# The scale's and the shift's columns as TensorE products of one moving column

## The edit

TensorE forms both columns itself: the stationary side is a 128 x 128 block of the part of wmod, no longer transposed on the host, and the moving side is one column of silu(c). There are 2 x 2 such products for each part. Those of the scale stand between the two stretches of idle products at the start; those of the shift are a new stage `sa` behind `proj` 0 0. The stage `wbias` moves one place back, behind `proj` 0 1. VectorE's sums (two for each part) go away, it reads the columns from PSUM, and `wc` 1 (the query weights) stands ahead of `SA`. The row of silu(c) is still made, since a later stage reads it.

```diff
--- before.py
+++ after.py
@@ -100,7 +100,7 @@
 ]
 
 PE_ORDER = [
-    ("XT", 0, 0), ("wmean", 0), ("XT", 0, 1), ("wmean", 1), ("proj", 0, 0), ("wbias",), ("proj", 0, 1),
+    ("XT", 0, 0), ("wmean", 0), ("XT", 0, 1), ("wmean", 1), ("proj", 0, 0), ("sa",), ("proj", 0, 1), ("wbias",),
     ("proj", 0, 2), ("XT", 1), ("XT", 2), ("proj", 1, 0), ("proj", 1, 1), ("XT", 3), ("proj", 1, 2), ("KT", 0),
     ("proj", 2, 0), ("proj", 2, 1), ("QT", 0), ("proj", 2, 2), ("garow",), ("S", 0, 0, 0), ("S", 0, 1, 0),
     ("KT", 1), ("QT", 1), ("proj", 3, 0), ("S", 1, 0, 0), ("S", 1, 0, 1), ("proj", 3, 1), ("T", 0, 0),
@@ -140,7 +140,7 @@
 ]
 
 DVE_ORDER = [
-    ("stats", 0), ("wc", 0), ("SA",), ("wc", 1), ("scales", 0), ("stats", 1), ("silu",), ("scales", 1),
+    ("stats", 0), ("wc", 0), ("wc", 1), ("SA",), ("scales", 0), ("stats", 1), ("silu",), ("scales", 1),
     ("consts",), ("stats", 2), ("queries", 0), ("srow",), ("ropeQ", 0), ("scales", 2), ("queries", 1),
     ("KT", 0), ("stats", 3), ("QT", 0), ("ropeQ", 1), ("queries", 2), ("S", 0, 0, 0), ("QT", 1), ("S", 0, 1, 0),
     ("KT", 1), ("S", 1, 0, 0), ("ropeQ", 2), ("scales", 3), ("ga",), ("S", 1, 0, 1), ("queries", 3),
@@ -205,6 +205,8 @@
         turn_banks = (banks[0], banks[1]), (banks[2], banks[7])
 
         s_row_ps = banks[3][:, 0:D]
+
+        ca_ps, sa_ps = banks[6][:, D:D + KD], banks[3][:, D:D + KD]
         y_banks = [(banks[5], banks[6]), (banks[3], banks[7])]
 
         last_banks = banks[7], banks[4]
@@ -274,9 +276,8 @@
         idle, ones = keep("idle", [P, P]), keep("ones", [P, P])
         bv_rows, bv_col, wo_sum = keep("bv_rows", [P, P]), keep("bv_col", [P, 1]), keep("wo_sum", [P, D])
         brow = keep("brow", [P, QKV])
-        products = [brow[:, k * D:(k + 1) * D] for k in range(KD)]
         c_cols, c_exp, c_sig, c_rec, s_cols = (keep(n, [P, KD]) for n in ("c_cols", "c_exp", "c_sig", "c_rec", "s_cols"))
-        mod_cols, modA_cols = keep("mod_cols", [P, 6, KD]), keep("modA_cols", [P, len(MOD_A), KD])
+        mod_cols = keep("mod_cols", [P, 6, KD])
         gb_size, s_row = keep("gb_size", [P, KD]), keep("s_row", [P, D])
         stats, mv = keep("stats", [P, GROUP, 6]), keep("mv", [P, CHUNKS + SLOTS, GROUP, 2])
         r1, r2 = keep("r1", [P, GROUP]), keep("r2", [P, GROUP])
@@ -300,6 +301,7 @@
         l_mask, l_wgt, l_bgt, l_b1, l_b2 = (sem(n) for n in ("l_mask", "l_wgt", "l_bgt", "l_b1", "l_b2"))
         l_raw = [sem(f"l_raw{i}") for i in range(RAW_RING)]
         s_gT, s_out, l_g = sem("s_gT"), sem("s_out"), [sem(f"l_g{e}") for e in range(E)]
+        dve_silu, pe_ca, pe_sa = sem("dve_silu"), sem("pe_ca"), sem("pe_sa")
         pe_srow, l_wga, pe_wmean, pe_wbias = sem("pe_srow"), sem("l_wga"), sem("pe_wmean"), sem("pe_wbias")
         pe_garow, pe_cvrow, pe_proj = sem("pe_garow"), sem("pe_cvrow"), sem("pe_proj")
         pe_KT, pe_QT, pe_S, pe_T, pe_PV = sem("pe_KT"), sem("pe_QT"), sem("pe_S"), sem("pe_T"), sem("pe_PV")
@@ -500,6 +502,15 @@
                         elif f == FT - 1:
                             last.then_inc(pe_tail, 1)
 
+                def columns(to, weights_, loaded):
+
+                    pe.wait_ge(loaded, 16)
+                    for j in range(KD):
+                        for k in range(KD):
+                            last = nc.tensor.matmul(to[:, j:j + 1], weights_[:, k, j * P:(j + 1) * P], s_cols[:, k:k + 1],
+                                                    start=(k == 0), stop=(k == KD - 1))
+                    return last
+
                 def fill(times):
 
                     for n in range(times):
@@ -507,6 +518,8 @@
 
                 pe.wait_ge(dve_idle, 1)
                 fill(FIRST_FILL)
+                pe.wait_ge(dve_silu, 1)
+                columns(ca_ps, wmodA_raw[:, MOD_A[CA] * KD:(MOD_A[CA] + 1) * KD, :], l_ca).then_inc(pe_ca, 1)
                 pe.wait_ge(dve_idle, 2)
                 for k in range(KD):
                     pe.wait_ge(dve_diag, k + 1)
@@ -530,6 +543,8 @@
                             pe.wait_ge(l_wq, 16)
                             pe.wait_ge(dve_caq, 1)
                             rows_times(bank[:, KV:QKV], caq_rows, w_q).then_inc(pe_wmean, 1)
+                    elif kind == "sa":
+                        columns(sa_ps, wmodA_raw[:, MOD_A[SA] * KD:(MOD_A[SA] + 1) * KD, :], l_sa).then_inc(pe_sa, 1)
                     elif kind == "wbias":
                         pe.wait_ge(dve_sa, 1)
                         pe.wait_ge(l_wq, 16)
@@ -879,11 +894,8 @@
                     nc.vector.tensor_copy(s_rows[:], s_cols[:].unsqueeze(2).broadcast_to([P, KD, P])).then_inc(dve_srows, 1)
 
                 def shift_columns():
-
-                    dve.wait_ge(l_sa, 16)
-                    sa = modA_cols[:, MOD_A[SA], :]
-                    columns_of(SA, sa, wmodA_raw, MOD_A[SA], s_row_ps, products)
-                    nc.vector.tensor_copy(sa_rows[:], sa.unsqueeze(2).broadcast_to([P, KD, P])).then_inc(dve_sa, 1)
+                    dve.wait_ge(pe_sa, 1)
+                    nc.vector.tensor_copy(sa_rows[:], sa_ps.unsqueeze(2).broadcast_to([P, KD, P])).then_inc(dve_sa, 1)
 
                 def centred_weights(n):
                     if n == 0:
@@ -1106,19 +1118,17 @@
                 dve.wait_ge(act_c, 1)
                 step(nc.vector.tensor_scalar_add(c_sig[:], c_exp[:], 1.0))
                 step(nc.vector.reciprocal(c_rec[:], c_sig[:]))
-                step(nc.vector.tensor_tensor(s_cols[:], c_cols[:], c_rec[:], ALU.mult))
+                nc.vector.tensor_tensor(s_cols[:], c_cols[:], c_rec[:], ALU.mult).then_inc(dve_silu, 1)
+                dve.wait_ge(dve_silu, 1)
                 dve.wait_ge(pool_ident, 2)
                 for k in range(KD):
                     nc.vector.tensor_scalar(s_diag[:, k, :], ident_sb[:], s_cols[:, k:k + 1], None, ALU.mult).then_inc(dve_diag, 1)
-                dve.wait_ge(pe_srow, 1)
-                dve.wait_ge(l_ca, 16)
-                ca = modA_cols[:, MOD_A[CA], :]
-                columns_of(CA, ca, wmodA_raw, MOD_A[CA], s_row_ps, products)
-                nc.vector.tensor_scalar(ca_rows[:], ca.unsqueeze(2).broadcast_to([P, KD, P]), 1.0, 1.0 / D,
+                dve.wait_ge(pe_ca, 1)
+                nc.vector.tensor_scalar(ca_rows[:], ca_ps.unsqueeze(2).broadcast_to([P, KD, P]), 1.0, 1.0 / D,
                                         ALU.add, ALU.mult).then_inc(dve_modA, 1)
-                nc.vector.tensor_scalar_add(mod_cols[:, CA, :], ca, 1.0)
-                nc.vector.tensor_scalar(mod_cols[:, CAQ, :], ca, 1.0, SCALE, ALU.add, ALU.mult)
-                nc.vector.tensor_scalar(caq_rows[:], ca.unsqueeze(2).broadcast_to([P, KD, P]), 1.0, SCALE / D,
+                nc.vector.tensor_scalar_add(mod_cols[:, CA, :], ca_ps, 1.0)
+                nc.vector.tensor_scalar(mod_cols[:, CAQ, :], ca_ps, 1.0, SCALE, ALU.add, ALU.mult)
+                nc.vector.tensor_scalar(caq_rows[:], ca_ps.unsqueeze(2).broadcast_to([P, KD, P]), 1.0, SCALE / D,
                                         ALU.add, ALU.mult).then_inc(dve_caq, 1)
                 for kind, *where in DVE_ORDER:
                     if kind == "stats":
@@ -1136,6 +1146,7 @@
                     elif kind == "SA":
                         shift_columns()
                     elif kind == "srow":
+                        dve.wait_ge(pe_srow, 1)
                         nc.vector.tensor_copy(s_row[:], s_row_ps).then_inc(dve_srow, 1)
                     elif kind == "silu":
                         silu_rows()
@@ -1323,7 +1334,7 @@
         "w": np.stack([w1, w2], axis=2),
         "b1": A(L0_ffn_b1).reshape(TILES, P).T,
         "b2": A(L0_ffn_b2).reshape(E, KD, P).transpose(2, 0, 1),
-        "wmodA": np.stack([by_partition(mod[part].T) for part in ("sa", "ca")]),
+        "wmodA": np.stack([by_partition(mod[part]) for part in ("sa", "ca")]),
         "wmodB": by_partition(np.concatenate([mod["sb"], mod["cb"], mod["gb"]], axis=1).T),
         "wga": by_partition(mod["ga"]),
     }
```

## The computation

```python
mod = (_silu(L0_c) @ L0_wmod).reshape(L0_c.shape[0], 6, 1, -1)
sa, ca, ga, sb, cb, gb = (mod[:, n] for n in range(6))
...
h = _layernorm(x, axis=-1) * (1 + ca) + sa      # x is 2 x 2048 x 256
x = x + ga * attention(h, Wq, Wk, Wv, Wo)       # two query heads, one head of keys and values, rope, causal
h = _layernorm(x, axis=-1) * (1 + cb) + sb
x = x + gb * mixture(h)                         # 8 experts, 256 -> 1024 -> 256, weighted by a gate
```

## Where the time went without the edit

| | |
|---|---|
| time, median of 3 runs | 268.59 us (268.32 to 306.9) |
| the profiled execution | 268.2 us, span of its slowest core 266.5 us |
| spans of the 8 cores | 265.4 to 266.5 us |
| busy, share of the span | TensorE 98%, weight loads 82%, VectorE 71%, ScalarE 51%, GpSimd 51% |
| chain that ended last | TensorE 94%, DMA 3%, VectorE 1%, issue 1% |

### Its profile

One profiled execution on the slowest core, in us unless ns is written; L12 is line 12 of the kernel. 1 busy time (PEld: TensorE's weight loads), 2 busy tenths in 40 slices (PEclk: granted clock), 3 DMA queues, 4 the chain that ended last, 5 costly groups with the idle time before them and its releaser, 6 DMA issues.

```text
span 266.5 us, 3906 instructions; the slowest of 8 cores (265.4 to 266.5 us)
## 1 busy us (share of the span) xinstructions
PE 260.7 (98%) x1344; PEld 219.6 (82%) x1347; DVE 188.5 (71%) x415; ACT 137.0 (51%) x261; POOL 137.2 (51%) x109
## 2 busy tenths in 40 slices
PE   8899999999999999999999999999999999999994
PEld 8777667788899999988888888888888888888884
DVE  2898988988479846987588468647838746845745
ACT  2264557387786476745353544445353544444350
POOL 1027947543038004475368738756665854873800
PEclk9999999999999999999999999999999999999999
DMA  5993000042022300422853584223142233222002
GB/s 123 315 326 112 0 0 1 2 159 85 2 77 81 82 0 4 156 82 71 211 194 124 106 163 164 81 79 113 52 153 79 79 109 130 81 79 79 0 2 79
DMA packets 9427, 25.52 MB, mean 96 GB/s; under 512 B 1696, under 2 KB 1984, under 8 KB 9408
## 3 DMA queue, kind: packets, MB, share of 16 engines
q1 hardware_dynamic: 9120, 24.75, 30.5%
q10 hardware_dynamic: 288, 0.52, 0.5%
HBM read 24.72 MB, written 0.54 MB: 95 GB/s over the span
## 4 chain that ended last, share of the span: by engine, by line
PE 94%; DMA 3%; DVE 1%; issue 1%; SPq 0%; DVEq 0%
PE bank L464 11%; PE bank L465 11%; PE bank L466 11%; PE bank L492 11%; PE bank L494 11%; PE bank L493 11%; PE bank L573 7%; PE bank L638 7%; PE bank L623 3%; DMA w_kv<-wkvT_dram 3%; PE bank L605 2%; PE bank L442 2%; PE bank L607 2%; PE bank L606 2%; PE bank L557 1%
## 5 line engine op out<-in xcount | busy, mean ns | idle before, releaser
L1076 DVE TENSOR_TENSOR h_lo<-g_sb,h_hi 128x512 fp32r<-128x512 f32 (+1 forms) x72 | 69.9, 979 | 52.1 <-ACT h_hi L791 51.7
L788 ACT ACTIVATE g_sb<-bank,b_cols 128x512 f32<-128x512 f32 (+1 forms) x72 | 46.3, 643 | 84.5 <-PE bank L466 83.8
L1261 POOL TENSOR_TENSOR w_lo<-w_raw,w_hi 128x512 fp32r<-128x512 f32 x32 | 42.3, 1321 | 87.7 <-DVE w_hi L1086 87.7
L492 PE MATMUL bank<-h_hi,w_hi 128*128 128x512 f32 (+1 forms) x152 | 54.3, 357 | 0.0
L493 PE MATMUL bank<-h_hi,w_lo 128*128 128x512 f32 (+1 forms) x152 | 54.0, 355 | 0.0
L494 PE MATMUL bank<-h_lo,w_hi 128*128 128x512 f32 (+1 forms) x152 | 54.0, 355 | 0.0
L464 PE MATMUL bank<-h_hi,w_hi 128*128 128x512 f32 (+1 forms) x144 | 53.6, 372 | 0.0
L465 PE MATMUL bank<-h_lo,w_hi 128*128 128x512 f32 (+1 forms) x144 | 52.7, 366 | 0.0
L466 PE MATMUL bank<-h_hi,w_lo 128*128 128x512 f32 (+1 forms) x144 | 52.6, 365 | 0.0
L1262 POOL TENSOR_TENSOR w_lo<-w_raw,w_hi 128x512 fp32r<-128x512 f32 x32 | 47.7, 1491 | 0.0
L791 ACT ACTIVATE h_hi<-bank,b_cols 128x512 fp32r<-128x512 f32 (+1 forms) x72 | 45.9, 637 | 0.0
(11 more groups left out here) (180 smaller groups left out, 334.1 us busy)
## 6 DMA issues: line engine op xcount, KB each, us to landing
w_raw<-w_dram SPq DMA_DIRECT2D x32, 512.0 KB, 3.3
g_rows<-gates_scratch SPq DMA_DIRECT2D x8, 256.0 KB, 6.2
x_tok<-x_dram SPq DMA_DIRECT2D x3, 512.0 KB, 10.3
angles<-angles_dram SPq DMA_DIRECT2D x4, 256.0 KB, 13.3
wmodB_raw<-wmodB_dram SPq DMA_DIRECT2D x1, 768.0 KB, 13.0
wmodA_raw<-wmodA_dram ACTq DMA_DIRECT2D x1, 256.0 KB, 3.3
x_tok<-x_dram ACTq DMA_DIRECT2D x1, 256.0 KB, 6.0
x_tok<-x_dram SPq DMA_DIRECT2D x1, 256.0 KB, 5.8
```

Source lines behind the costliest of these rows:

```text
L492: nc.tensor.matmul(y, hi, h_hi[:, ring, tokens], start=(f == 0), stop=False)
L788: nc.scalar.activation(g_sb[:, u % G_RING, tokens], source, ACT.Gelu_apprx_tanh, bias=bias).then_inc(act_g, 1)
L1076: nc.vector.tensor_tensor(h_lo[:, u % H_RING, tokens], g_sb[:, u % G_RING, tokens], h_hi[:, u % H_RING, tokens].bitcast(F32), ALU.subtract ...
L1261: nc.gpsimd.tensor_tensor(w1_lo[:, slot], w1_raw[:, raw], w1_hi[:, slot].bitcast(F32), ALU.subtract)
```

## Measured

Slower: a run takes 0.9% more time than it did.

The changed kernel takes 271.01 us (median of 6 runs, 270.87 to 271.28) against 268.27 us beside it: 1.009 times the kernel before, 95% interval 1.0072 to 1.0108, so about 2.4 us slower by the ratio and 2.7 us by the medians. Once more, where the kernel before took 268.36 us, it was 1.0102 times (1.0069 to 1.0135). The 306.9 us in the table of before is one disturbed execution, which no comparison here uses.

What follows compares the result with a forecast made beforehand. TensorE was taken to bound the start from w_kv's landing at 9.0 us. The shift's +0.9 us and the scale's +0.2 us sum to +1.1 us on 268.59, so 269.7 us, range 268.7 to 270.7 us.

Steps and rivals of the forecast that it cites:

- what bounds the start: From w_kv's landing at 9.0 us, TensorE bounds the start, busy 8.98 of 9.00 us between 9 and 18 us.
- VectorE's relief: VectorE gives up four sums of 0.42 us each beside the bounding path; worth about nothing.
- the shift's eight passes: Behind 9 us, on TensorE's path: eight passes with a weight load each, priced at +0.9 us.
- 0.9 less 0.74 leaves +0.2 us: Before w_kv lands, the scale's eight passes push idle products and first transposes; 0.9 us against 0.74 us slack.
- The slowdown named as possible: From 9 to 18 us, thin products lower the granted clock: about +9 us, some 278 us; over 2% slower: 0.02.

## Review

### Why the forecast had the direction and was too small

The forecast was 1.1 us slower, 269.7 us with a range up to 270.7 us. It came 2.4 to 2.7 us slower, 271.01 us, just above the range.

**The main cause** of the loss, about 1.5 of the 2.4 us, is that the one-column products stand in the stretch in which TensorE is kept busy to reach its full pace. On five of eight cores of the changed kernel the pace of a 128-column pass went from 0.213 to 0.11 us only between 9.6 and 10.8 us, where every core of the kernel before had the full pace before 8 us. The kernel ends with its slowest core, and in each of its six executions some cores had a span of the late group, 268.2 us or more. Four useless one-column products put into the kernel before in the same place brought 1.0057 times its time (1.0036 to 1.0077), with the late pace on five of eight cores; the changed kernel with these products 128 columns wide, so with more work, fell to 1.0034 times (1.0017 to 1.0051), from 1.0090 (1.0072 to 1.0108), with the late pace on none.

**Right: what bounds the start.** It was said that TensorE is full from 9 us on, that VectorE's relief is worth about nothing, and that what TensorE gets behind that point is paid in full. VectorE became 2.0 us less busy and nothing ended earlier. Behind the first 16-transpose group the two kernels run alike, 249.0 and 248.9 us to the end.

**Right in kind, and in size partly by luck: the shift's eight passes.** They were put at 0.9 us, at the lower of two bounds, from transposes (0.11 us a pass) and idle products (0.17 us). They take 0.79 us, 0.099 us a pass. Their new neighbours add 0.11 us, as two stages of products that ran together now run apart (2.69 us against 2.58). The forecast had this at nothing, so that its 0.9 us agrees with the sum of both is luck. With the shift's columns alone on TensorE the kernel took 269.98 us, 1.0038 times the kernel before, 1.0 us.

By the Trainium skill, TensorE: Matmul & The Clock Gate, section LDWEIGHTS, a weight load takes its columns over 1.2 GHz. By that page eight loads of 128 columns would take an estimated 0.85 us, 107 ns each. The trace's 0.79 us at full pace is close; at the slow pace the eight passes took 1.50 us, and there the measurement decides.

**Wrong: the scale's passes, "0.9 less 0.74 leaves +0.2 us".** This step took the price of a pass at full pace into a stretch where the pace is about half, and held all that stands behind it, idle products and transposes, at their old length. On the slowest core the eight passes took 1.50 us, 0.19 each. The row of silu(c), the idle products and the first transposes behind them became 1.21 us longer than on the same core before. These 2.71 us used up the slack in front of the load of the key weights, and the first product that needs them started at 10.87 us instead of 9.02. Of these 1.85 us, 0.27 came back, as that group itself took 0.86 us instead of 1.13 without a wait ahead. Net 1.58 us where 0.2 had been forecast, and with the shift's 0.79 and 0.11 us that is 2.5 us, the difference of the two spans, 269.0 and 266.5. With the four products 128 columns wide that first product started at 9.22 us, 0.20 us behind the kernel before, just what had been forecast. But this too is no proof of the sum: the eight passes took 1.95 us there, and the idle products behind them 0.62 us less than on the same core before. The rows that the forecast rested on held the warning: twelve idle passes in 2.04 us, 0.17 each, are neither of the two paces but a mix, so the pace changes within them.

**The slowdown named as possible**, thin products that bring TensorE to its lower clock from 9 to 18 us, for some 9 us more, named the right kind of cause in the wrong place. In the profiled execution no core lost its full pace in that stretch once it had it; five reached it 3 to 5 us later than the same cores of the kernel before.

That the engine starts slow and is released by activity is what the Trainium skill says, TensorE: Matmul & The Clock Gate, Part 1: 1.2 GHz by default and 2.4 GHz once released, at a moment that differs from run to run. The trace agrees in the ratio (0.213 and 0.11 us a pass), and in that the moment differs from core to core of one launch. That a stretch of one-column products shifts the moment is what the runs of this case show.

**Not settled.** With the scale's products moved behind the second idle stretch the kernel took 272.32 us, 1.0125 times the kernel before (1.0078 to 1.0172): the pace was early on seven of eight cores, but the scale's columns then came too late for VectorE's order, and the first projection waited 0.77 us for the centred weights. Another order on VectorE was not tried. The eighth core, the slowest, had the late pace with no one-column product ahead of its idle products, behind a gap of 0.56 us in which TensorE waited for VectorE; what that gap did was not tested. Nor is it shown what decides which cores have the late pace, since the same products left three of eight cores of the changed kernel early, or how few one-column products would do.

### What to carry to other kernels

Where a kernel keeps TensorE busy with idle products at its start, that stretch is not free space: four thin products put into it delayed the full pace by 3 to 5 us on five of eight cores and cost about 1.5 us, and padding them to 128 columns took about that much off again (1.0034 against 1.0090 times the kernel before). Before pricing an instruction, read the pace of its own stretch from passes of one shape. And where the metric is the slowest of several cores, look at every core: a delay that hits three or five of eight is the delay of the kernel.

### What was not expected of the hardware

In the profiled execution the mean granted clock of every core of the changed kernel reads 1.000, and 1.00 in the very microsecond (7.5 to 8.5 us) in which core 5 runs at the slow pace (6 passes, against 9 on core 0). The change of pace is to be seen in the length of passes alone.

The moment of the doubling fell, in one launch of one program, at about 5.3 us on core 0 and 10.8 us on core 5 of the changed kernel, with TensorE busy without a gap on both. The kernel before has it between about 4.7 and 7.1 us, a spread that its waits for the first tokens and the key weights mostly hid.

A pass of one moving column, with its own weight load, takes 0.099 us at full pace and 0.19 us at the slow one. A 128-column pass takes 0.11 and 0.213 us, so at either pace the narrow one saves little.
